# One score sum per dense unit, and a table guess for each root

**Trace summary.** One profiled execution on the slowest core, in us unless ns is written; L12 is line 12 of the kernel. 1 busy time (PEld: TensorE's weight loads), 2 busy tenths in 40 slices (PEclk: granted clock), 3 DMA queues, 4 the chain that ended last, 5 costly groups with the idle time before them and its releaser, 6 DMA issues.

```text
span 13826.1 us, 293376 instructions
## 1 busy us (share of the span) xinstructions
PE 12313.9 (89%) x72741; PEld 9076.1 (66%) x74018; DVE 11098.9 (80%) x54041; ACT 9505.2 (69%) x23680; POOL 8715.6 (63%) x8324
## 2 busy tenths in 40 slices
PE   5899988988899989998999899989998899889998
PEld 3666666666666666666666666666666666666666
DVE  6888888888888888888888887888788888888885
ACT  4666667666676667666667666767676676667766
POOL 4666666666666666666666666666666666666664
PEclk9888888898888888888888888888888888888888
DMA  2121122222212222112212221212122211212121
GB/s 63 43 43 42 41 43 42 42 40 42 43 42 40 42 43 43 40 42 43 43 40 42 42 43 41 41 43 42 41 41 42 43 42 41 42 43 43 40 42 34
DMA packets 293017, 583.42 MB, mean 42 GB/s; under 512 B 151616, under 2 KB 153792, under 8 KB 291008
## 3 DMA queue, kind: packets, MB, share of 16 engines
q0 software_dynamic: 268288, 547.36, 19.1%
q1 hardware_dynamic: 22976, 15.96, 0.4%
HBM read 558.59 MB, written 4.19 MB: 41 GB/s over the span
## 4 chain that ended last, share of the span: by engine, by line
PE 72%; DVE 16%; issue 5%; ACT 5%; DVEq 2%; DMA 0%; POOL 0%; ACTq 0%; another core or an unknown queue 0%; SPq 0%; POOLq 0%
PE bank L1038 26%; PE bank L1003 18%; PE bank L1008 6%; PE bank L996 6%; PE bank L901 3%; DVE top_i L1124 2%; DVE picked L1122 2%; DVE top_s L1118 2%; PE bank L857 2%; ACT kv L747 2%; DVEq L1054 1%; DVE top_s L1128 1%; PE bank L978 1%; PE bank L977 1%; DVE nmax L1399 1%
## 5 line engine op out<-in xcount | busy, mean ns | idle before, releaser
L542 POOL DMA_INDIRECT kv<-memory_table,rows x8192 | 8591.4, 1049 | 4889.3 <-DVE rows L1288 2431.1
L1038 PEld LDWEIGHTS bank<-table,wgt 128*128 128x128 f32 x32768 | 4504.6, 204 | 496.4 <-issue 68.7
L1038 PE MATMUL bank<-table,wgt 128*128 128x128 f32 x32768 | 4679.1, 289 | 6.6
L727 ACT ACTIVATE wgt<-bank 128x512 f32<-128x512 f32 x4096 | 2434.1, 594 | 2332.7 <-PE bank L1008 2329.7
L714 ACT ACTIVATE short<-bank,short_col 128x512 bf16<-128x512 f32 x4096 | 2793.1, 682 | 440.4 <-remote 440.4
L747 ACT ACTIVATE kv<-kv,weight 128x128 f32<-128x128 f32 x8192 | 2560.0, 394 | 0.0
L1003 PE MATMUL bank<-s_mid,sel 128*128 128x512 bf16 x4096 | 1664.8, 406 | 109.7 <-ACT wgt L727 41.7
L1003 PE MATMUL bank<-s_lo,sel 128*128 128x512 bf16 x4096 | 1656.3, 404 | 0.0
L1008 PE MATMUL bank<-short,push_down 128*128 128x512 bf16 x4096 | 1648.6, 402 | 0.3 <-ACT short L714 0.3
L996 PE MATMUL bank<-stair,sel 128*128 128x512 bf16 x3843 | 1553.1, 404 | 0.0
L1003 PE MATMUL bank<-s_hi,sel 128*128 128x512 bf16 x3072 | 1239.7, 404 | 264.7 <-DVE s_lo L1362 167.5
(11 more groups left out here) (277 smaller groups left out, 18817.7 us busy)
## 6 DMA issues: line engine op xcount, KB each, us to landing
kv<-memory_table,rows POOLq DMA_INDIRECT x8192
out<-h SPq DMA_DIRECT2D x128, 32.0 KB, 1.4
feat<-feature_table,feat_idx POOLq DMA_INDIRECT x128, 3.3
params_sb<-params SPq DMA_DIRECT2D x1, 1944.5 KB, 10.1
kv<-params SPq DMA_DIRECT2D x1, 1280.0 KB, 5.9
sim<-tokens SPq DMA_DIRECT2D x1, 64.0 KB, 9.7
table<-memory_table SPq DMA_DIRECT2D x1, 0.5 KB, 31.5
```

Of the source, the lines that this page charges most:

```text
L542: pool.indirect_dma_start(kv[:, h, t, :], None, memory_table, bass.IndirectOffsetOnAxis(rows[k][:, h, t:t + 1], 0)).then_inc(kv_landed[h], 16)
L727: nc.scalar.activation(wgt[u % 2][:, :, :].rearrange("p c t -> p (c t)"), ps_s[:, :], ACT.Exp).then_inc(wgt_ready, 1)
L1038: ins = mm(ps_acc[:, h * T:(h + 1) * T], wgt[u % 2][:, j, :], table[:, h, c, :], start=(c == 0 and h == 0), stop=(c == CHUNKS - 1), skip_g ...
```

**Timings so far.**

| | before |
|---|---|
| median of three runs | 13,816.07 us |
| profiled execution, time and span | 13,827.97 us, 13,826.1 us |
| TensorE busy | 12,313.9 us, 89% |
| VectorE busy | 11,098.9 us, 80% |
| ScalarE busy | 9,505.2 us, 69% |
| GpSimd busy | 8,715.6 us, 63% |
| mean granted TensorE clock | 0.886 |
| chain that ended last | TensorE 72%, VectorE 16%, issue 5%, ScalarE 5% |
| of it by line | L1038 26%, L1003 18%, L1008 6%, L996 6% |

**Reference program.**

```python
HEADS, NUM_KEYS, PK_TOPK, FINAL_TOPK = 8, 64, 16, 16
q = (x @ Wq_pk).reshape(b, n, P, HEADS, DIM_KEY).transpose(2, 0, 1, 3, 4)
sim = jnp.einsum('pbnhd,pkhd->pbnhk', q, pk_keys)
scores, idx = jax.lax.top_k(sim, PK_TOPK)             # for each of two sides
index = idx0[..., :, None] + idx1[..., None, :] * NUM_KEYS
score = scores[0][..., :, None] + scores[1][..., None, :]
final_scores, pk_idx = jax.lax.top_k(score, FINAL_TOPK)
final_scores = jax.nn.softmax(final_scores, axis=-1)
k = jnp.einsum('bnhk,bnhkd->bnhd', kv_scores, keys_table[ind])
v = jnp.einsum('bnhk,bnhkd->bnhd', kv_scores, values_table[ind])
...
def _ln(x, w, b, eps=1e-05):
    return (x - m) * jax.lax.rsqrt(v + eps) * w + b
```

**Patch.** A unit no longer covers 2 keys by 64 partners, but 8 keys by 16 partners. The three pieces of both sides' scores and the stair of both sides lie side by side in the rows of one tile of 128 rows, so one matmul adds all six pieces. Sixteen such tiles pair the four blocks of each side; the four with equal block numbers come from TensorE and ScalarE, the other twelve are put together by DMA within SBUF. VectorE splits the scores before they are transposed. Each root's guess is now ScalarE's exp(-ln(v + eps)/2), followed by one Newton step on VectorE. The table is loaded in the new order at the start by 32 DMAs, activation tables are chosen by hand, the mixer and the last part have norm buffers of their own, and the ticks are other ones.

```diff
-SLOTS = 4
-UNITS = CHUNKS * DENSE // SLOTS
+UNITS = CHUNKS
+BLOCK = 16
+BLOCKS = KEYS // BLOCK
...
+def unit_of(u):
+    shift, block, half = u // (2 * BLOCKS), u % (2 * BLOCKS) // 2, u % 2
+    return shift, block, half, (2 * block + half) * BLOCKS + (block + shift) % BLOCKS
...
+            def dense(n, turn, k):      # SP
+                yield
+                count = value(sp, n * BLOCKS)
+                sp.wait_ge(params_landed, 16)
+                sp.wait_ge(denseT_taken, count)
+                for d in range(1, BLOCKS):
+                    sp.dma_start(tiles[64:128, d, :, :], tiles[64:128, 0, :, :]).then_inc(tiles_landed[d], 16)
+                    sp.dma_start(tiles[0:64, d, 0:BLOCKS - d, :], tiles[0:64, 0, d:BLOCKS, :]).then_inc(tiles_landed[d], 16)
+                    sp.dma_start(tiles[0:64, d, BLOCKS - d:BLOCKS, :], tiles[0:64, 0, 0:d, :]).then_inc(tiles_landed[d], 16)
...
+            def root_guess(part, n, which, variance):      # ScalarE
+                w = norms[part]
+                ...
+                act.wait_ge(var_ready[part], count)
+                use(EXP_AND_LN)
+                nc.scalar.activation(w["log"][:, :], variance, ACT.Ln, bias=eps_col[:, :])
+                act.drain()
+                nc.scalar.activation(w["guess"][:, :], w["log"][:, :], ACT.Exp, scale=-0.5).then_inc(guess_ready[part], 1)
...
             def dense(n, turn, k):      # ScalarE
-                copy(s_hi[:, :], ps_d[:, 0:DT])
-                copy(stair[:, :], ps_s[:, 0:DT]).then_inc(denseT_taken, 1)
+                for b in range(BLOCKS):
+                    ...
+                    copy(tiles[:, 0, b, :], [ps_s, ps_d][b % 2][:, :]).then_inc(denseT_taken, 1)
...
             def dense(n, turn, k):      # TensorE
+                for b in range(BLOCKS):
+                    ...
+                    for h in range(DENSE):
+                        ins = mm([ps_s, ps_d][b % 2][:, h * T:(h + 1) * T],
+                                 pieces[:, h, b, :, :, :].rearrange("p s m k -> p (s m k)"), ident_b[:, :], start=True, stop=True)
+                    ins.then_inc(denseT_ready, 1)
                 def score_sum(u):
-                    for j, (c, h, heads, at) in enumerate(strips(u)):
-                        pick = sel[:, 2 * c:2 * c + 2, :].rearrange("r a k -> r (a k)")
-                        for m, part in enumerate((s_hi, s_mid, s_lo)):
-                            mm(ps_s[:, at:at + heads * T], pick, part[:, h * T:(h + heads) * T],
-                               start=(j == 0 and m == 0), stop=False)
+                    shift, block, half, _ = unit_of(u)
+                    mm(ps_s[:, :], pick_keys[:, half, :], tiles[:, shift, block, :], start=True, stop=False)
...
             def root_of(...):      # VectorE
-                V.tensor_scalar(var[:, :], raw, EPS, None, ALU.add)
-                V.tensor_scalar(minus_half[:, :], raw, EPS, -0.5, ALU.add, ALU.mult)
-                done()
-                V.tensor_scalar(rstd[:, :].bitcast(I32), var[:, :].bitcast(I32), -0.5, ROOT_GUESS, ALU.mult, ALU.add)
-                done()
-                for _ in range(NEWTON_STEPS):
-                    V.scalar_tensor_tensor(newton[:, :], rstd[:, :], minus_half[:, :], rstd[:, :], ALU.mult, ALU.mult)
-                    done()
-                    V.scalar_tensor_tensor(rstd[:, :], newton[:, :], 1.5, rstd[:, :], ALU.add, ALU.mult)
-                    done()
+                V.tensor_scalar(w["minus_half"][:, :], raw, EPS, -0.5, ALU.add, ALU.mult)
+                yield
+                dve.wait_ge(guess_ready[part], count)
+                done()
+                V.scalar_tensor_tensor(w["newton"][:, :], w["guess"][:, :], w["minus_half"][:, :], w["guess"][:, :],
+                                       ALU.mult, ALU.mult)
+                done()
+                V.scalar_tensor_tensor(w["rstd"][:, :], w["newton"][:, :], 1.5, w["guess"][:, :], ALU.add, ALU.mult)
+                done()
...
+            # VectorE, in select: the split, ahead of the transposes
+                for m in range(3):
+                    piece = pieces[:, :, :, :, m, :].rearrange("p h b s k -> p (h b s) k")
+                    V.tensor_copy(piece, whole)
+                    if m < 2:
+                        done()
+                        V.tensor_tensor(whole, whole, piece, ALU.subtract)
+                        done()
...
             def dense(n, turn, k):      # VectorE
-                V.tensor_tensor(s_r1[:, :], ps_d[:, 0:DT], s_hi[:, :], ALU.subtract)
-                done()
-                V.tensor_copy(s_mid[:, :], s_r1[:, :])
-                done()
-                V.tensor_tensor(s_r1[:, :], s_r1[:, :], s_mid[:, :], ALU.subtract)
-                done()
-                V.tensor_copy(s_lo[:, :], s_r1[:, :]).then_inc(split_ready, 1)
```

More of the change, by code:

```diff
@@ L39 @@
 CHUNKS = KEYS * KEYS // 128
-SLOTS = 4
-UNITS = CHUNKS * DENSE // SLOTS
+UNITS = CHUNKS
+BLOCK = 16
+BLOCKS = KEYS // BLOCK
 TICKS = {
+    "SP dense": (8,),
     "SP after": (82,),
[L46 to L53, removed]
[9 rows of a table removed]
[L63 to L71, removed]
@@ new lines @@
+    "ACT mixer": (16.13, 18.72, 18.72, 21.72, 25.12, 27.22, 36.8, 42.76, 45.76, 55.83, 66.88, 95.36,),
+    "ACT select": (11.5, 85.12,),
+    "ACT dense": (1.3, 2.01, 12.27, 17.88, 20.09, 20.09, 24.21, 25.23, 28.14, 32.05, 32.05, 34.81, 35.67, 36.38,
+        41.58, 49.64, 55.69, 58.48, 70.5, 76.6, 85.42, 88.15, 93.01, 97.13, 109.46, 109.86, 109.92, 109.92, 110, 110,
+        110, 110, 110, 110, 110, 110, 110,),
+    "ACT sums": (1.17, 12.89, 12.89, 14.49, 23.26, 23.26, 23.26, 25.07, 35.92, 55.49, 57.81, 58.33, 59.29, 65.98,
+        74.78, 89.8, 95.6, 108.69, 108.69, 108.69,),
@@ L72 @@
+    "DVE dense": (110,),
+    "DVE after": (6.95, 15.99, 15.99, 29.13, 36.55, 38.05, 44.26, 48.01, 55.36, 62.71, 70.06, 75.74, 80.49, 99.99,
+        100.6, 106.58, 109.64,),
 }
@@ L178, in build_program @@
         tok_mask = sb("tok_mask", [T, 1])
[L179 to L182, removed]
+        norms = {part: {name: sb(f"{name}_{part}", [T, cols]) for name, cols in
+                        (("stats", 6), ("mv", 2), ("minus_half", 1), ("log", 1), ("guess", 1), ("rstd", 1), ("newton", 1))}
+                 for part in ("mixer", "after")}
         var_n = sb("var_n", [T, 1])
-        rstd = sb("rstd", [T, 1])
-        newton = sb("newton", [T, 1])
+        eps_col = sb("eps_col", [T, 1])
         tmp = [sb(f"tmp{k}", [T, D]) for k in range(2)]
@@ L244, in build_program @@
         partners_n = sb("partners_n", [T, DENSE, TOP])
[L245 to L251, removed]
+        sd = sb("sd", [T, DENSE, BLOCKS, 2, BLOCK])
+        pieces = sb("pieces", [T, DENSE, BLOCKS, 2, 4, BLOCK], BF16)
+        tiles = sb("tiles", [128, BLOCKS, BLOCKS, DT], BF16)
+        short = sb("short", [128, DT], BF16)
         push_down = sb("push_down", [128, 128], BF16)
         short_col = sb("short_col", [128, 1])
-        wgt = [sb(f"wgt{k}", [128, SLOTS, T]) for k in range(2)]
-        s_r1 = wgt[1][:, :, :].rearrange("p c t -> p (c t)")[:, 0:DT]
+        wgt = [sb(f"wgt{k}", [128, DENSE, T]) for k in range(2)]
+        key_at = wgt[0][:, 0, 0:2 * BLOCK].rearrange("p (s k) -> p s k", s=2)
+        stair_at = wgt[0][:, 1, 0:BLOCK]
         quarter = half // 4
@@ L343, in build_program @@
         fused_taken = sem("fused_taken")
+        var_ready = {part: sem(f"var_ready_{part}") for part in ("mixer", "after")}
+        guess_ready = {part: sem(f"guess_ready_{part}") for part in ("mixer", "after")}
         xn_ready = sem("xn_ready")
@@ L377, in build_program @@
         denseT_taken = sem("denseT_taken")
-        split_ready = sem("split_ready")
+        tiles_landed = [sem(f"tiles_landed{d}") for d in range(BLOCKS)]
         unit_ready = sem("unit_ready")
@@ L455, in timed, with each_sequence @@
                 yield tick
-        def each_sequence(eng, of, mixer, select, dense, sums, after):
+        def each_sequence(eng, of, mixer, select, dense, sums, after, at_end=lambda: None):
             def turn(n):
@@ L500, in _ @@
             sp.dma_start(tok_i[:, :], tokens).then_inc(tokens_landed, 16)
-            sp.dma_start(table[:, :, :, :], memory_table[GATHERED * KEYS * KEYS:HEADS * KEYS * KEYS, :]
-                         .rearrange("(h c p) d -> p h c d", h=DENSE, p=128)).then_inc(table_landed, 16)
+            for a in range(128 // BLOCK):
+                for b in range(BLOCKS):
+                    sp.dma_start(table[a * BLOCK:(a + 1) * BLOCK, :, b:CHUNKS:BLOCKS, :].rearrange("k h r d -> k (h r) d"),
+                                 memory_table[GATHERED * KEYS * KEYS:HEADS * KEYS * KEYS, :]
+                                 .rearrange("(r a b k) d -> a b k r d", a=128 // BLOCK, b=BLOCKS, k=BLOCK)[a, b]
+                                 ).then_inc(table_landed, 16)
             def nothing(n, turn, k):
@@ L562, in copy, with use @@
                 return nc.scalar.activation(o, i, ACT.Copy)
```

(86 more changed lines are left out.)

101 lines of the change are left out of this document (64 added, 37 removed), and 18 rows, old and new, of the table TICKS.

**Effect.** The kernel now needs 5.7% less time.

The kernel takes 13,031.25 us (median of four runs, 13,019.73 to 13,038.57) against 13,816.56 us before: a ratio of 0.943, 95% interval 0.9414 to 0.9447. It is 785 us faster, where 1,470 us were forecast, and it lies just above the forecast range.

A forecast was written before the change was run, and what follows sets the result against it. The prediction took TensorE to bound the dense stretches and VectorE to set the pace elsewhere. It summed 8 + 3.5 = 11.5 us per sequence, times 128 is 1,470 us, giving 12,350 us, range 11,900 to 12,950.

The forecast's parts named there:

- TensorE bounds the dense stretches: Dense stretches: TensorE was the limit, one unit taking 1.96 us, exp to exp, with five 512-column matmuls at 0.22 us.
- the unit falls only to 1.7 us: Dense unit without two score matmuls: 1.7 us rather than TensorE's 1.53, worth 8 us per sequence.
- a second loop of exp, `short` and push: Within each unit: exp, next unit's short, push, exp; 0.49 + 0.68 + 0.47 = 1.64 us, about 1.7 with a semaphore's delay.
- ScalarE's other work falls into this chain: In the units' exp, short, push loop: ScalarE's other work, scaling gathered rows above all, gets about 5 us more.
- the DMAs that pair the tiles run behind the first units: Pairing of tiles: its DMAs were to run behind the first eight units.
- roots and split give 3.5 us per sequence: Where VectorE sets the pace: seven roots' saved Newton steps, 3 to 4 us on the path; the score split leaves it.
- The two terms: Per sequence: 8 us from the shorter units and 3.5 us from VectorE's roots and split, 11.5 us together.
- the first term: Units with two fewer score matmuls: 8 us per sequence.
- The clock: Seven roots wait 2.5 us each for ScalarE, TensorE gets the low clock: 18 us per sequence, 14,500 us; slower had 0.04.

**Why the time fell, and by less than forecast.**

**The main cause.** The kernel fell from 13,816.6 to 13,031.3 us because a dense unit lost two 512-column matmuls, in an order of the engines' work and with roots that let the shorter unit count. With the score matmul issued three times and all else as after the change it took 13,785 us, a ratio of 0.9969 to before: 754 of the 785 us hang on the two matmuls, given that order and those roots. The shares of the parts don't add up to the gain: with the old roots put back in the new order the kernel took 14,612 us, 1,581 more, and with the old roots in the new order the same two matmuls were worth only 47 us (14,659 against 14,612 us). And in the old order no piece gained: tiles and single score sum with old roots took 13,907 us, the new roots alone 13,816 us, the whole change 14,141 us. The steps that the old order lacked had places that I chose, so 14,141 us is that order's time with my places and not its best. No run has the new order on the kernel before, and which parts of the new order matter is not settled.

**That TensorE bounds the dense stretches.** Right for steady units: one took 1.97 us before, and with three score matmuls put back into the changed kernel it took 1.97 us again.

**That the unit falls only to 1.7 us, as a second loop of exp, `short` and push runs through it, and that this is worth 8 us per sequence.** The mechanism was right, and this term of the sum was sized too large. The loop takes 1.79 us: the push starts 0.15 us after `short` ends, where 0.06 had been allowed. So a unit saves 0.18 us and not 0.26. Measured in place, the two matmuls are worth 754 / 128 = 5.9 us per sequence, which is 0.18 us for each of 32 units. That the product with all 32 came out is in part luck: on average only 15 of 31 gaps between exps are steady in the kernel after (11 in the kernel before), the others are stretched by work of other sequences and merely grew by about as much when the matmuls were put back.

**That ScalarE's other work falls into this chain, about 5 us more of it.** ScalarE is busy for 3.7 us more per sequence (9,979.8 against 9,505.2 us in all), and the forecast sum had no term for it. With `short` cut to 64 of 512 columns ScalarE was busy for 1,379 us less in all and the kernel gained 314 us, for load and loop together; what the load alone costs is not shown.

**That the DMAs that pair the tiles run behind the first units.** Right: among TensorE's waits in the kernel after there is none for them.

**That roots and split give 3.5 us per sequence.** This step failed in kind. It took VectorE for the pace in stretches where it was the busiest engine and counted its saved time as saved. All that isn't the two matmuls, new order included, gives 37 us in all (13,822.7 us before in that comparison, 13,785.3 us with the change and three score matmuls): in the profiled executions 94 us in the loop and 3 behind it, less 62 at the start. The earlier split was not measured by itself. The roots alone took 879 us of VectorE's time away and moved the kernel by a ratio of 1.0001, as its largest wait became that for ScalarE's guess, 580.5 us: from its first step on VectorE to its last, a root of the mixer then took 3.2 us, where a root had taken 2.1 (medians from the starts in the traces). Put back in the new order, the old roots cost 1,581 us, nearly twice the 843 us by which VectorE's busy time rose. TensorE's products stand behind the transpose of the normalized input in program order, and there it waited for the root in 127 sequences, 427.3 us in total, where the new roots leave 28.4 us. And TensorE was granted a mean clock of 0.850 rather than 0.897, and the same matmuls kept it busy for 847 us more; its idle time rose by 741 us. The other waits were not followed one by one. A root's price is thus not its duration, but whether another engine's next work stands behind it, and what that engine's clock does then.

**Left out: the start.** The table now comes in 32 DMAs for 16 partitions each. The first exp of a unit came at 234.8 us rather than 173.1, which costs 62 us. In the view of waits TensorE waited 80.4 us for the table rather than 15.2, and with the new roots alone and the table in one DMA the first exp came at 173.6 us.

**The sum.** The two terms were forecast as 8 and 3.5 us in each of 128 sequences, 1,470 us in all. Measured are 754 us for the first term and 37 us for all else, start included, together 791 us; the 785 us of the result stand against a slightly lower time of before.

**What holds the kernel now.** Not the loop alone. With `short` cut to 64 of 512 columns a steady unit fell from 1.79 to 1.54 us, which is 1,024 us if each unit counted, and the kernel gained 314 us. With the push freed from its wait and the products moved ahead of the chosen sum, the steady unit fell to about 1.6 us and the kernel rose by 59 us. The rest of the sequence, from the exp of unit 32 to the exp of the next unit 2, takes 25.4 us and took 24.7 before, so neither fewer matmuls nor fewer Newton steps shortened it. The granted clock averages 0.68 there and 0.97 in the rest of a sequence (0.70 and 0.94 before). The attention's and the mixer's steps hand over between three engines in this stretch; which of them sets its length is not shown.

**The clock** was named as the way to be slower, with roots that wait for ScalarE, 18 us per sequence and 14,500 us (12,350 us and 128 times 18 would be 14,650). It did not come: the mean granted clock rose slightly, from 0.886 to 0.897. A lower clock, 0.850, came with the old roots put back in the new order. It also shows in single sequences, as in these two lines of the timeline of the kernel after, the same four matmuls at two times, at a granted clock of 0.50 (1.2 GHz) and of 1.00 (2.4 GHz):

```profile
6073.71 3.78 PE L911 MATMUL bank<-w_scores,x_new 64*128 64x512 f32 x4
...
6176.28 1.98 PE L911 MATMUL bank<-w_scores,x_new 64*128 64x512 f32 x4
```

In the first case the next exp came 13.35 us after the last, in the second 7.57 us. TensorE had been idle for 1.24 us shortly before the clock fell in the first case, and for 0.89 us before the same work in the second. But the idle time alone doesn't decide it: this fall came in 11 of the 31 sequences at the loop's edge (the loop's body holds four sequences), and in the others TensorE was idle for 1.24 us at the same place, the clock stayed up and the next exp came after 7.9 us. The 11 falls cost some 60 us in all. The sequences at the loop's edge, one in four, took 103.9 us on average and the others 98 to 99; before, they took 109.0 and 106. The Trainium skill, TensorE: Matmul & The Clock Gate, section "Wait — 56ns, not 53.3ns?", gives 215.7 ns from matmul to matmul at 512 columns on the full clock and 426.7 on the lower; the trace agrees, with 0.21 to 0.22 us in a steady unit and 0.42 to 0.43 us at 6,084 us in the slow stretch.

**What to carry to other kernels.**

Price an instruction that is taken away by what stands behind it in another engine's order, in the stretch where it lies; busy time freed on an engine can be worth nothing (879 us of VectorE's gave 0 here), and the same instructions can cost nearly twice their length in another order (1,581 us for 843), about half of it as longer matmuls at a lower granted clock. Count how many rounds of a loop are really steady before a saving per round is multiplied: with a shorter `short`, 0.25 us for 32 units would have been 8 us per sequence, with 15 steady gaps of 31 it would have been 3.8, and 2.5 came out. When a pipeline over several engines has a fixed program order, judge a change together with an order made for it: the same change was 2.3% slower than before in the old order, with places guessed for its added steps, and 5.7% faster in its own.

**What the hardware showed that was not expected.**

- A second activation table costs no more than its load: 1.28 us each, with the next instruction starting 1.29 us after the load's start, and in 377 of the 513 loads of the kernel after a gap of 0.02 us ahead of it. The other 136 follow idle time of ScalarE, mostly 0.6 to 0.8 us and mostly spent waiting for TensorE (90.9 of 128.0 us). The Trainium skill, ScalarE: Activation LUTs, section "What ACT_TABLE_LOAD costs", gives about 1,283 ns for the load, which agrees, and about 2.66 us with a drain, of which this trace shows nothing at those 377 loads; the measurement decides. As Ln and Exp are in one set, 14 of them per sequence added only 4 loads in all, from 509 to 513.
- An activation over 64 columns took 0.31 us and one over 512 columns 0.68 us, so one eighth of the columns saved little over half of the time.
- A Ln on one column took 0.29 us and the Exp behind it 0.20; from the start of the one to the end of the other are 0.56 us, against 1.76 us for the bit guess and three Newton steps on VectorE with their drains (5982.50 to 5984.26 in the timeline with the old roots put back). With its one Newton step the new root takes at least 1.19 us from the Ln's start, and with its waits 2.8 us in the mixer (median in the kernel after).
